# B of the scans loaded by DMA, three PSUM banks each for heads and decays, weight fold moved to chunks 3 and 4

## The chip, the cores and the metric

The kernel runs on one core of a Trainium2 chip. The metric is the device time of one execution in microseconds. A core has a matrix engine (PE), a vector engine (DVE), a scalar engine (ACT), a general engine (POOL) and a queue engine (SP) that here issues all DMAs. Each runs its own instruction stream in order, and they meet only at semaphores. SBUF is the working memory, PSUM holds 8 banks of 128x512 float32; PE writes only to PSUM, and POOL works on SBUF only.

## The reference, cut to what matters

Four layers run one after the other on x (2 batches, 1024 tokens, 256 columns). Layer 0 is a Mamba layer and layer 1 has two state space scans (one forward, one backward in time); layers 2 and 3 are attention layers, which the change doesn't touch. A scan does, for each of 512 channels and 16 states:

```
dA = exp(dt[:, :, None] * A)
h  = h * dA + (dt * u)[:, :, None] * B[:, None, :]      # along the 1024 tokens
y  = einsum('bdn,bn->bd', h, C)
```

dt comes from a softplus, and dt, B and C are products of u with a weight of 96 columns (64 for dt, 16 for B, 16 for C). In layer 1 the input of a scan is a product of two weights without a nonlinearity between them, `x Wz Wc`; the kernel multiplies Wz and Wc once and calls that the fold (a weight part and a bias part, for each of the two scans).

## The kernel before, in words

The scans are cut into 12 chunks (`WORK`, NK = 12) of 512 tokens: chunks 0 to 3 are layer 0 (two batches, two halves), chunks 4 to 11 layer 1 (forward pair, backward pair, for each batch). The second chunk of a pair starts from the state that the first left (`second`; its scans read `hlast`). A chunk has 32 steps (`HALVES`): two pairs of 128-channel tiles times 16 states. One step, numbered `at`, is this:

- PE `spread` (L1303): one bf16 matmul copies row n of B to all 128 partitions, into PSUM bank 2 or 3. B stands there as three bf16 parts (`bcs`), which ACT and POOL split (`split_rows`, L1456, L1587, L1015, L1023) and three small DMAs place.
- DVE `load` (L1776): hbuf = w * B, 128x1024, w = dt*u from SBUF and B from PSUM.
- ACT `decays` (L1601): two activations exp(dt*A), one each into PSUM banks 6 and 7.
- DVE `scan` (L1791): two scans of 128x512, with the decays from PSUM and hbuf in SBUF.
- In first chunks, ACT `save` (L1609) keeps the last column of the state.
- SP `load_c` (L873): row n of C from DRAM to all partitions of `cbuf`, 256 KB, three buffers.
- POOL (L1097): hbuf = hbuf * C, 128x1024, both from SBUF. It waits for the scans (in second chunks) or for the save (in first ones).
- PE `add_state` (L1323): two fp32 matmuls with the identity add hbuf to PSUM banks 0 and 1.

hbuf is a ring of four (`RING`), so `load(at)` waits until the sum of step at-4 is done. DVE issues load(at+1) and then scan(at); PE runs two steps behind.

Beside these steps each engine prepares the next chunk. A generator `beside(j)` yields slot numbers, and a piece of the work is issued after the step whose number has reached its slot: normalization, turning, projections (`from_x`, L1215), convolution, `low_rank` (L1239), the dt product (L1246), softplus on ACT, dt + log and dt*u on POOL (`scan_inputs`, L1028, L1031, eight instructions of 128x512 per chunk), in layer 0 the convolution of one tile on POOL (L976 to L982), in layer 1 norm and skip on POOL (five instructions of 128x1024), gates and residual sums on DVE. All matmul groups of this side work ("heads") go in the order of the list `GROUPS` through two PSUM banks, 4 and 5: `begin` waits until the group two before it has been taken. The fold (L1169, L1177) runs at the end of chunks 1 and 2, from slot 26 on, each of its weight groups in one piece, and ACT takes it out at slot 30 (L1523).

SP's stream interleaves all this in order: the C loads, and at slot 25 of a chunk `spread_inputs` for the next one, which waits for the split parts. At slot 6 of chunk 0 SP loads the weights of layer 1 (3968 KB), and at slot 4 of chunk 11 those of layers 2 and 3.

Of the kernel before, what the change touches and what calls it, by code (L numbers as in the profile page):

```python
# [31 lines left out]
RING = 4  # L32
CRING = 3
# [49 lines left out]
EP = KE - 1  # L83
NK = len(WORK)
# [12 lines left out]
def prologue_groups(k):  # L97
    c = WORK[k]
    names = [("xT", 2)] if k in FRESH else []
    if c.layer == 0:  # L100
        names += [("xi", 4), ("z", 4), ("cv", EP)]
# [8 lines left out]
for _j in range(NK + 1):  # L110
    if _j == 0:
        GROUPS += [("ada", 1, i) for i in range(len(ADA_PIECES[1]))]
    _next = prologue_groups(_j + 1) if _j + 1 < NK else []
    _early = KD if _next and WORK[_j + 1].layer == 0 else 0
    GROUPS += _next[:_early]
    if _j - 1 in GATED:
        GROUPS += [("out", _j - 1, i) for i in range(2)]
    GROUPS += _next[_early:]
    if _j in (1, 2):
        GROUPS += [("fold", _j - 1, i) for i in range(1 + KD)]  # L120
# [35 lines left out]
def build(nc, x, cond_t, cols_in, rows_in, ada_w, ada_b, w0, w1, wdt, w23, mask2_row, mask2_col, mask3_row, mask3_col,  # L156
          out):
    ctx = ExitStack()
    with ctx:
# [19 lines left out]
        bcs = sb("bcs", [3 * 2 * NS, SEQ], BF16)  # L179
        ident = sb("ident", [P, P])  # L180
        pick = sb("pick", [3 * NS, NS], BF16)
        heads = sb("heads", [P, P])
        diag_d = sb("diag_d", [P, KE, P])
# [23 lines left out]
        scr_c = nc.dram_tensor("scr_c", [NK, NS, TC], F32)  # L207
# [55 lines left out]
        b_raw = wl23_flat[RANK:RANK + NS, 1536:2048]  # L263
        b_parts = [wl23_flat[RANK:RANK + NS, 3072 + n * 256:3328 + n * 256].bitcast(BF16) for n in range(3)]
# [5 lines left out]

        bc_raw, bc_rest = hflat[RANK:XP, 0:SEQ], hflat[RANK:XP, SEQ:2 * SEQ]
# [22 lines left out]
        def group_bank(key):  # L294
            return psum[:, 4 + G[key] % 2, :]
# [19 lines left out]
        b_hi, b_rest, b_mid, b_low = sem("b_hi"), sem("b_rest"), sem("b_mid"), sem("b_low")  # L315
        b_placed, c_stored, ld_c = sem("b_placed"), sem("c_stored"), [sem(f"ld_c{n}") for n in range(CRING)]
        exp_ready, log_ready, dt_ready, w_ready = sem("exp_ready"), sem("log_ready"), sem("dt_ready"), sem("w_ready")
        diag_ready, conv_diag_ready, out_weights_ready = sem("diag_ready"), sem("conv_diag_ready"), sem("out_weights_ready")
        bcast, dbu, decay = sem("bcast"), sem("dbu"), sem("decay")
# [522 lines left out]
        def _(sp):  # L842
# [23 lines left out]
            def load_c(at):  # L866
                k, h = divmod(at, HALVES)
                n = h % NS
                if h == 0:
                    sp.wait_ge(c_stored, 16 * (k + 1))  # L870
                if at >= CRING:
                    sp.wait_ge(weighed, at - CRING + 1)
                sp.dma_start(cbuf[:, at % CRING, :], scr_c[k, n:n + 1, :].to_broadcast([P, TC])).then_inc(ld_c[at % CRING], 16)  # L873
# [12 lines left out]
            def beside(j):  # L886
# [9 lines left out]
                if j == NK - 1:  # L896
                    yield 4
                    sp.wait_ge(w_ready, KE * NK)
                    sp.wait_ge(out_weights_ready, 2 * BATCH)
                    sp.wait_ge(b_placed, 48 * NK)  # L900
                    sp.wait_ge(c_stored, 16 * NK)
# [24 lines left out]
            for b in range(BATCH):  # L926
                for n in range(3):
                    at = 2 * NS * n + b * NS
                    sp.dma_start(scr_mask[b, n:n + 1, :], bcs[at:at + 1, :]).then_inc(mask_stored, 16)
            sp.wait_ge(mask_stored, 48 * BATCH)  # L930
            spread_inputs(0)
            for j in range(NK):
# [17 lines left out]
        def _(pool):  # L950
# [55 lines left out]
            def scan_inputs(k):  # L1006

                dt, w = dts[k % 2], ws[k % 2]
                late = WORK[k].layer
                yield 21 + late  # L1010
                if k:
                    pool.wait_ge(weighed, HALVES * (k - 1) + 22 + late)
                pool.wait_ge(b_hi, k + 1)
                pool.wait_ge(taken_act, taken(G["xp", k, 0]))
                pool.tensor_tensor(b_raw, b_raw, b_parts[0], ALU.subtract).then_inc(b_rest, 1)  # L1015
                pool.wait_ge(b_rest, k + 1)
                yield 23 + late
                if k:
                    pool.wait_ge(weighed, HALVES * (k - 1) + 24 + late)
                pool.wait_ge(b_mid, k + 1)  # L1020
                if k:
                    pool.wait_ge(b_placed, 48 * k)
                pool.tensor_tensor(b_parts[2], b_raw, b_parts[1], ALU.subtract).then_inc(b_low, 1)  # L1023
                pool.wait_ge(b_low, k + 1)
                for e in range(KE):
                    yield 24 + late + 2 * e
                    pool.wait_ge(log_ready, k * KE + e + 1)
                    pool.tensor_tensor(dt[:, e, :], dt[:, e, :], w[:, e, :], ALU.add).then_inc(dt_ready, 1)  # L1028
                    yield 25 + late + 2 * e
# [30 lines left out]
            pool.memset(pick[:, :], 0.0).then_inc(made, 1)  # L1060
# [3 lines left out]
            pool.wait_ge(made, 5)  # L1064
            pool.affine_select(out=ident[:, :], in_=ident[:, :], compare_op=ALU.not_equal, fill=1.0, base=0,
                               pattern=[[-1, P]], channel_multiplier=1).then_inc(made, 1)
            for part in range(3):
                pool.affine_select(out=pick[:, :], in_=pick[:, :], compare_op=ALU.not_equal, fill=1.0,
                                   base=-NS * part, pattern=[[-1, NS]], channel_multiplier=1).then_inc(made, 1)
                pool.wait_ge(made, 7 + part)  # L1070
# [3 lines left out]
            pool.wait_ge(made, 10)  # L1074
            pool.affine_select(out=by_head, in_=by_head, compare_op=ALU.is_ge, fill=0.0, base=HD - 1,
                               pattern=[[HD, P // HD], [0, HD]], channel_multiplier=-1).then_inc(made, 1)
            pool.wait_ge(made, 11)
# [27 lines left out]
        def _(pe):  # L1105
# [57 lines left out]
            def fold(d):  # L1163
# [3 lines left out]
                for m in range(KE):  # L1167
# [5 lines left out]
                    yield 26 + m  # L1173
                for m in range(KD):
# [3 lines left out]
                    last.then_inc(grouped, 1)  # L1178
                    yield 29 + m
# [69 lines left out]
            def beside(j):  # L1249

                k = j + 1
                if j == 0:
                    yield from conditioning(1)
                early = k < NK and WORK[k].layer == 0
# [8 lines left out]
                c = WORK[k]  # L1263
                if k in FRESH and not early:
                    yield 12
                    turn(k)
                if c.layer == 0:
                    for e in range(KE):
                        yield 8 + e
                        from_x("xi", k, e, w_in, e * P)  # L1270
                    for e in range(KE):
                        yield 12 + e
                        from_x("z", k, e, w_in, DI + e * P)
                    for e in range(EP):
                        for n in convolve(k, e):
                            yield 15 + 2 * e
                    yield 21
# [11 lines left out]
                for e in range(KE):  # L1289
                    yield 22 + c.layer + 2 * e  # L1290
                    steps_of(k, e)
                if j in (1, 2):
                    yield from fold(j - 1)

            def spread(at):

                k, h = divmod(at, HALVES)
                n = h % NS
                if at >= 2:
                    pe.wait_ge(dbu, at - 1)  # L1300
                if h == 0:
                    pe.wait_ge(b_placed, 48 * (k + 1))
                pe.matmul(psum[:, 2 + at % 2, :], pick[:, n:n + 1].to_broadcast([3 * NS, P]),  # L1303
                          bcs[0:3 * NS, k % 2 * TC:(k % 2 + 1) * TC], start=True, stop=True).then_inc(bcast, 1)
# [30 lines left out]
            for at in range(2):  # L1335
                spread(at)
# [18 lines left out]
        def _(act):  # L1355
# [93 lines left out]
            def split_rows(k):  # L1449
# [476 lines left out]
```

## Time and profile before

| what | value |
|---|---|
| median of 3 runs | 2417.23 us (2413.66 to 2427.77) |
| the profiled execution | 2424.35 us, its span 2422.6 us |
| busy: PE, DVE, ACT, POOL | 1977.2, 1931.8, 1214.5, 1162.7 us |
| chain that ended last: PE, DVE, POOL, issue | 44%, 25%, 12%, 10% |
| the scans' stage (first load to last gate) | about 75.7 to 1662.3 us of the span |
| DMA over the span | 146.90 MB, mean 61 GB/s |

Busy is the time in which an engine executes. A group of instructions is named by its line in the kernel and by what it writes and reads; "idle before" is the time its engine stood still just before them, with what ended it. In a timeline, instructions of one engine that overlap in their pipeline have starts that lie closer than their durations; the distance of starts is then what an instruction costs.

### The profile page before, as it was taken

To read this page: it belongs to the slowest core of one execution; us is meant where nothing else is said; L and a number is where in the kernel's file an instruction comes from. 1 tells how busy PE (TensorE), PEld (TensorE's weight loads), DVE (VectorE), ACT (ScalarE), POOL (GpSimd) and SP (SyncE) were. 2 spreads that over 40 slices of the span, in tenths; PEclk is the share of its full clock that TensorE was granted. 3 is DMA by queue.
4 is the path that set the end of the run, shared out by engine and by line. 5 is a ranking of instruction groups with operands and counts; after the bars stand their busy time and mean duration, and the time that the engine had idled before them with its cause. 6 is when DMAs were issued, how large, how long until landed. Compare 5 with 4: busy or idle time off the path is not lost.

```text
span 2422.6 us, 19179 instructions
## 1 busy us (share of the span) xinstructions
PE 1977.2 (82%) x5976; PEld 795.8 (33%) x5976; DVE 1931.8 (80%) x2217; ACT 1214.5 (50%) x2149; POOL 1162.7 (48%) x585
## 2 busy tenths in 40 slices
PE   6788888987978888878787979875665798999984
PEld 2232334433333233333332323323553323333323
DVE  1568886869898989899999899996666798888815
ACT  3436453454545455645545555532442336666673
POOL 1558575767777858677878686763001100000000
PEclk9789998989999999999999999998977769999997
DMA  5132121111222212222212222321000832231001
GB/s 191 50 119 65 58 61 46 62 57 60 67 66 68 74 62 77 64 61 66 73 63 75 69 68 70 128 75 44 0 1 24 141 70 29 28 42 14 2 1 35
DMA packets 78666, 146.90 MB, mean 61 GB/s; under 512 B 11774, under 2 KB 16574, under 8 KB 78028
## 3 DMA queue, kind: packets, MB, share of 16 engines
q1 hardware_dynamic: 78564, 145.68, 21.5%
q8 instruction: 47, 0.77, 0.1%
q14 instruction: 55, 0.45, 0.1%
HBM read 136.04 MB, written 9.01 MB: 60 GB/s over the span
## 4 chain that ended last, share of the span: by engine, by line
PE 44%; DVE 25%; POOL 12%; issue 10%; ACT 7%; DMA 1%; SPq 0%; DVEq 0%; POOLq 0%; ACTq 0%
PE psum L1323 12%; DVE hbuf L1791 10%; POOL hbuf L1097 9%; DVE hbuf L1776 5%; PE psum L561 5%; PE psum L1215 4%; PE psum L527 4%; PE psum L547 4%; DVE gain L765 3%; PE psum L1140 3%; PE psum L1239 2%; PE psum L1128 2%; PE psum L1223 1%; PE psum L1303 1%; PE psum L1191 1%
## 5 line engine op out<-in xcount | busy, mean ns | idle before, releaser
L1097 POOL TENSOR_TENSOR hbuf<-hbuf,cbuf 128x1024 f32<-128x1024 f32 x384 | 904.6, 2359 | 455.6 <-ACT hlast L1609 216.9
L1323 PE MATMUL psum<-hbuf,ident 128*128 128x512 f32 x1536 | 810.5, 653 | 184.2 <-POOL hbuf L1097 183.8
L1601 ACT ACTIVATE psum<-slots,cols 128x512 f32<-128x512 f32 x768 | 524.9, 685 | 514.1 <-DVE hbuf L1791 512.4
L1776 DVE TENSOR_TENSOR hbuf<-slots,psum 128x1024 f32<-128x1024 f32 x384 | 460.2, 1199 | 168.6 <-PE psum L1323 118.0
L1791 DVE TENSOR_TENSOR_SCAN hbuf<-psum,hlast,hbuf 128x512 f32<-128x512 f32 x384 | 470.1, 1265 | 28.3 <-ACT psum L1601 28.2
L1791 DVE TENSOR_TENSOR_SCAN hbuf<-psum,hbuf 128x512 f32<-128x512 f32 x384 | 447.1, 1204 | 33.6 <-ACT psum L1601 33.4
L1323 PEld LDWEIGHTS psum<-hbuf,ident 128*128 128x128 f32 x1536 | 277.7, 200 | 518.6 <-POOL hbuf L1097 259.2
L765 DVE TENSOR_REDUCE gain<-psum 128x1 f32<-128x512 f32 x512 | 314.4, 680 | 47.8 <-PE psum L527 47.6
L527 PE MATMUL psum<-slots 99*128 99x512 bf16 x512 | 214.7, 424 | 23.5 <-DVE gain L777 12.7
L547 PE MATMUL psum<-slots 102*128 102x512 bf16 x512 | 194.2, 387 | 6.4 <-ACT xn_flat L669 1.7
L1303 PE MATMUL psum<-bcs,pick 48*128 48x512 bf16 x384 | 153.3, 400 | 43.8 <-DVE hbuf L1776 41.0
L669 ACT ACTIVATE slots<-psum 128x512 f32<-128x512 f32 x256 | 133.7, 623 | 106.8 <-PE psum L547 106.8
L459 POOL COPY wl<-hbuf 128x512 f32<-128x512 f32 x8 | 4.9, 616 | 352.8 <-PE psum L561 352.7
L1303 PEld LDWEIGHTS psum<-bcs,pick 48*128 48x128 bf16 x384 | 36.1, 94 | 315.9 <-issue 161.2
L669 ACT ACTIVATE xn_flat<-psum 128x512 f32<-128x512 f32 x128 | 70.3, 606 | 81.0 <-PE psum L547 80.9
L547 PEld LDWEIGHTS psum<-slots 102*128 102x128 bf16 x512 | 49.3, 98 | 141.1 <-issue 50.2
L440 POOL MEMSET slots<- 6x12288 f32 x1 | 10.3, 10334 | 175.2 <-DVE xt L693 175.2
L1215 PE MATMUL psum<-slots,wl 128*128 128x512 f32 x192 | 91.4, 606 | 0.0
L527 PEld LDWEIGHTS psum<-slots 99*128 99x128 bf16 x512 | 51.2, 100 | 100.9 <-DVE gain L765 61.5
L561 PE MATMUL psum<-slots,wl 128*32 128x512 f32 x512 | 67.8, 651 | 7.5 <-issue 7.5
L669 ACT ACTIVATE wl<-psum 128x512 f32<-128x512 f32 x128 | 70.8, 622 | 3.6 <-PE psum L547 3.5
L1191 PE MATMUL psum<-w_gated,slots 128*128 128x256 f32 x256 | 63.7, 396 | 10.0 <-ACT slots L1438 8.6
(248 smaller groups left out, 2080.2 us busy)
## 6 DMA issues: line engine op xcount, KB each, us to landing
cbuf<-scr_c SPq DMA_DIRECT2D x384, 256.0 KB, 3.1
slots<-scr_qk SPq DMA_DIRECT2D x96, 128.0 KB
scr_qk<-slots SPq DMA_DIRECT2D x8, 512.0 KB, 12.8
wl<-in_w SPq DMA_DIRECT2D x1, 3968.0 KB, 12.4
wl<-in_ada_w SPq DMA_DIRECT2D x1, 3584.0 KB
rows<-in_rows_in SPq DMA_DIRECT2D x3, 896.0 KB, 6.2
xt<-in_x SPq DMA_DIRECT2D x2, 1024.0 KB, 12.9
wl<-in_w SPq DMA_DIRECT2D x2, 1024.0 KB, 9.4
```

Of the source, the lines that this page charges most:

```text
L527: pe.matmul(psum[:, 4 + n % 4, :], st[0:K_MAX, 0, h, i * P:(i + 1) * P], st[0:K_MAX, 1, h, half * 512:half * 512 + 512], start=True, stop= ...
L547: pe.matmul(psum[:, 1 + n % 3, :], st[0:K_EXP, 1, h, i * P:(i + 1) * P], st[0:K_EXP, 0, h, a * 512:a * 512 + 512], start=True, stop=True). ...
L561: last = pe.matmul(psum[h * 32:h * 32 + 32, 0, :], v_quad[job % 2][:, ip * 2 + il, h, :], probs[g % 2][h][:, il * 512:il * 512 + 512], sta ...
L669: act.activation(probs[g % 2][h][:, il * 512:il * 512 + 512], psum[:, 1 + n % 3, :], ACT.Exp).then_inc(exped, 1)
L765: dve.tensor_reduce(half_max[:, n % 2, at:at + 1], psum[:, 4 + n % 4, :], AX.X, ALU.max).then_inc(maxed, 1)
L1097: pool.tensor_tensor(hs, hs, cbuf[:, at % CRING:at % CRING + 1, :].to_broadcast([P, 2, TC]), ALU.mult).then_inc(weighed, 1)
L1215: last = pe.matmul(ps, w[:, m, at:at + P], src[:, m, :], start=m == 0, stop=m == KD - 1)
L1303: pe.matmul(psum[:, 2 + at % 2, :], pick[:, n:n + 1].to_broadcast([3 * NS, P]), bcs[0:3 * NS, k % 2 * TC:(k % 2 + 1) * TC], start=True, st ...
L1323: last = pe.matmul(psum[:, q, :], ident[:, :], hbuf[:, at % RING, q, :], start=False, stop=n == NS - 1, skip_group_check=True)
L1601: act.activation(psum[:, 6 + q, :], dts[k % 2][:, e, :], ACT.Exp, scale=coefficient(WORK[k], e, n)).then_inc(decay, 1)
L1776: dve.tensor_tensor(hbuf[:, at % RING, :, :], ws[k % 2][:, 2 * p:2 * p + 2, :], psum[:, 2 + at % 2:3 + at % 2, :].to_broadcast([P, 2, TC]) ...
L1791: dve.tensor_tensor_scan(hs, psum[:, 6 + q, way], hs, hlast[:, e, n:n + 1] if c.second else 0.0, ALU.mult, ALU.add).then_inc(scanned, 1)
```

## The change

- `spread`, `pick`, `bcs` and the split into three parts go: 384 matmuls, 12 times two ACT and two POOL instructions, 36 small DMAs. Instead B and C are stored together (`rows_out`, `scr_bc`), and SP loads each row of B as it does C: `load_b`, 384 DMAs of 256 KB into `bbuf`, two buffers, each waiting until the DVE load two before it has been done. The DVE `load` now reads w and B both from SBUF.
- The two banks that B held are given away: heads rotate over three banks (`GRING`), decays over three (`DRING`).
- The fold moves to chunks 3 and 4: the bias at slots 0 to 4, the weights from slot 7 on, two matmuls at a slot.
- In layer 0 the convolution's matmuls come before those of z; ACT and POOL slots move by one or a few.
- `diag_d` and the parts of the mask get other memory, so the weights of layers 2 and 3 are loaded at slot 22 of chunk 11.

```diff
-RING = 4
-CRING = 3
+RING, BRING, CRING = 4, 2, 3
+GRING, DRING = 3, 3
 ...
         def group_bank(key):
-            return psum[:, 4 + G[key] % 2, :]
+            return psum[:, Y + G[key] % GRING, :]
+
+        def decay_bank(i):
+            return psum[:, Y + GRING + i % DRING, :]
 ...
+            def load_b(at):
+                k, h = divmod(at, HALVES)
+                n = h % NS
+                if h == 0:
+                    sp.wait_ge(bc_stored, 16 * (k + 1))
+                if at >= BRING:
+                    sp.wait_ge(dbu, at - BRING + 1)
+                sp.dma_start(bbuf[:, at % BRING, :], scr_bc[k, n:n + 1, :].to_broadcast([P, TC])).then_inc(ld_b[at % BRING], 16)
 
             def spread_inputs(k):
                 sp.wait_ge(taken_act, taken(G["xp", k, 0]))
-                sp.dma_start(scr_c[k], xp_out[RANK + NS:XP, :]).then_inc(c_stored, 16)
-                sp.wait_ge(b_hi, k + 1)
-                sp.wait_ge(b_mid, k + 1)
-                sp.wait_ge(b_low, k + 1)
-                if k >= 2:
-                    sp.wait_ge(bcast, HALVES * (k - 1))
-                for n in range(3):
-                    sp.dma_start(bcs[n * NS:(n + 1) * NS, k % 2 * TC:(k % 2 + 1) * TC], b_parts[n]).then_inc(b_placed, 16)
+                sp.dma_start(scr_bc[k], xp_out[RANK:XP, :]).then_inc(bc_stored, 16)
 ...
                 if j == NK - 1:
-                    yield 4
+                    yield 22
+                    sp.wait_ge(summed, HALVES * j + NS + 1)
 ...
                 for h in range(HALVES):
-                    load_c(j * HALVES + h)
+                    at = j * HALVES + h
+                    if at + BRING - 1 < TOTAL:
+                        load_b(at + BRING - 1)
+                    load_c(at)
                     side.up_to(h)
 ...
             def begin(*key):
                 n = G[key]
-                if n >= 2:
-                    pe.wait_ge(taken_dve if BY_DVE[n - 2] else taken_act, taken(n - 2))
+                if n >= GRING:
+                    pe.wait_ge(taken_dve if BY_DVE[n - GRING] else taken_act, taken(n - GRING))
 ...
+            def fold_weights(d):
+
                 for m in range(KD):
                     ps = begin("fold", d, 1 + m)
                     for k in range(KE):
                         last = pe.matmul(ps, wz1[:, k, m * P:(m + 1) * P], wc1[:, d, k, :], start=k == 0, stop=k == KE - 1)
-                    last.then_inc(grouped, 1)
-                    yield 29 + m
+                        if k % 2:
+                            if k == KE - 1:
+                                last.then_inc(grouped, 1)
+                            yield 7 + 2 * m + k // 2 + 1
 ...
                 for h in range(HALVES):
                     at = j * HALVES + h
-                    if at + 2 < TOTAL:
-                        spread(at + 2)
                     if at >= 2:
                         add_state(at - 2)
                     side.up_to(h)
 ...
-                if 2 * at + q >= 2:
-                    act.wait_ge(scanned, 2 * at + q - 1)
-                act.activation(psum[:, 6 + q, :], dts[k % 2][:, e, :], ACT.Exp, scale=coefficient(WORK[k], e, n)).then_inc(decay, 1)
+                if 2 * at + q >= DRING:
+                    act.wait_ge(scanned, 2 * at + q - DRING + 1)
+                act.activation(decay_bank(2 * at + q), dts[k % 2][:, e, :], ACT.Exp, scale=coefficient(WORK[k], e, n)).then_inc(decay, 1)
 ...
-                dve.wait_ge(bcast, at + 1)
+                dve.wait_ge(ld_b[at % BRING], 16 * (at // BRING + 1))
                 if at >= RING:
                     dve.wait_ge(summed, at - RING + 1)
                 dve.tensor_tensor(hbuf[:, at % RING, :, :], ws[k % 2][:, 2 * p:2 * p + 2, :],
-                                  psum[:, 2 + at % 2:3 + at % 2, :].to_broadcast([P, 2, TC]), ALU.mult).then_inc(dbu, 1)
+                                  bbuf[:, at % BRING:at % BRING + 1, :].to_broadcast([P, 2, TC]), ALU.mult).then_inc(dbu, 1)
```

## Rows read from the trace of the kernel before

**Rows 1.** Busy per stretch of chunks 1, 3 and 6, and the sum over all 12.
```profile
237.70:389.30 151.60, 135.00 (x331) 57.79 (x329) 118.08 (x110) 72.62 (x113) 97.33 (x51) 0.93 0.19 58
...
540.60:671.80 131.20, 105.05 (x237) 40.27 (x238) 122.61 (x122) 64.75 (x105) 96.16 (x46) 0.92 0.21 63
...
924.20:1043.50 119.30, 101.49 (x224) 36.32 (x223) 109.33 (x98) 67.83 (x127) 86.63 (x42) 0.99 0.23 71
...
sum 1586.60, PE 1328.83 PEld 504.39 DVE 1380.16 ACT 806.41 POOL 1123.08; mean PE 110.74 PEld 42.03 DVE 115.01 ACT 67.20 POOL 93.59
```
Columns: stretch, length, busy of PE, PEld, DVE, ACT, POOL; granted clock; DMA share; GB/s.

**Rows 2.** The page's costliest groups: busy, mean ns, idle before and its releaser.
```profile
L1097 POOL TENSOR_TENSOR hbuf<-hbuf,cbuf 128x1024 f32<-128x1024 f32 x384 | 904.6, 2359 | 455.6 <-ACT hlast L1609 216.9
L1323 PE MATMUL psum<-hbuf,ident 128*128 128x512 f32 x1536 | 810.5, 653 | 184.2 <-POOL hbuf L1097 183.8
...
L1776 DVE TENSOR_TENSOR hbuf<-slots,psum 128x1024 f32<-128x1024 f32 x384 | 460.2, 1199 | 168.6 <-PE psum L1323 118.0
L1791 DVE TENSOR_TENSOR_SCAN hbuf<-psum,hlast,hbuf 128x512 f32<-128x512 f32 x384 | 470.1, 1265 | 28.3 <-ACT psum L1601 28.2
L1791 DVE TENSOR_TENSOR_SCAN hbuf<-psum,hbuf 128x512 f32<-128x512 f32 x384 | 447.1, 1204 | 33.6 <-ACT psum L1601 33.4
...
L1303 PE MATMUL psum<-bcs,pick 48*128 48x512 bf16 x384 | 153.3, 400 | 43.8 <-DVE hbuf L1776 41.0
```

**Rows 3.** Waits of DVE: us in total, times, the longest.
```profile
DVE hbuf L1776 <- PE psum L1323: 118.0, 70, 11.4
DVE hbuf L1791 <- ACT psum L1601: 61.6, 28, 4.1
```

**Rows 4.** Timeline of one steady step in chunk 11 (start, duration, instruction).
```profile
1600.44 1.19 DVE L1776 TENSOR_TENSOR hbuf<-slots,psum 128x1024 f32<-128x1024 f32 x1
...
1600.66 2.36 POOL L1097 TENSOR_TENSOR hbuf<-hbuf,cbuf 128x1024 f32<-128x1024 f32 x1 [1.13 <-DVE hbuf L1791]
1601.55 2.45 DVE L1791 TENSOR_TENSOR_SCAN hbuf<-psum,hlast,hbuf 128x512 f32<-128x512 f32 x2
...
1603.92 1.19 DVE L1776 TENSOR_TENSOR hbuf<-slots,psum 128x1024 f32<-128x1024 f32 x1
```

**Rows 5.** Timeline of DVE, then of POOL, near 543 us.
```profile
543.02 0.83 DVE L1676 SCALAR_TENSOR_TENSOR gain<-wl,rows 128x256 f32<-128x256 f32 x1
543.78 2.56 DVE L1677 SCALAR_TENSOR_TENSOR shift<-wl,rows 128x256 f32<-128x256 f32 x1
...
543.54 2.52 POOL L1097 TENSOR_TENSOR hbuf<-hbuf,cbuf 128x1024 f32<-128x1024 f32 x1
```

**Rows 6.** The same near 114 us.
```profile
113.51 1.99 DVE L1729 TENSOR_TENSOR slots<-slots 2x1792 f32<-2x1792 f32 x1
...
113.98 3.73 POOL L1097 TENSOR_TENSOR hbuf<-hbuf,cbuf 128x1024 f32<-128x1024 f32 x1 [3.43 <-ACT hlast L1609]
```

**Rows 7.** Durations of L1676 (after 1793 us) and L1688: ns min/median/max.
```profile
L1676 DVE SCALAR_TENSOR_TENSOR gain<-ada,rows x4: 424/425/427, 1793.0 to 2390.1; 128x256 f32<-128x256 f32 x4
...
L1688 DVE TENSOR_TENSOR hbuf<-hbuf x1: 1217/1217/1217, 15.9 to 15.9; 32x1024 f32<-32x1024 f32 x1
```

**Rows 8.** POOL's side work from 120 to 1580 us, by form.
```profile
L1028 POOL TENSOR_TENSOR slots<-slots 128x512 f32<-128x512 f32 x44 | 56.3, 1279 | 0.0
L1031 POOL TENSOR_TENSOR slots<-slots 128x512 f32<-128x512 f32 x44 | 56.1, 1275 | 0.6
...
L980 POOL TENSOR_SCALAR slots<-xn_flat,cols 128x512 f32<-128x512 f32 x9 | 14.1, 1568 | 0.1
...
L982 POOL TENSOR_TENSOR slots<-slots 128x512 f32<-128x512 f32 x9 | 11.4, 1269 | 0.1
...
L1000 POOL TENSOR_TENSOR xn_flat<-xn_flat,rows 128x1024 f32<-128x1024 f32 x4 | 9.5, 2370 | 0.0
```

**Rows 9.** SP's loads of C (L873), all 384: issue to landing.
```profile
DMA to landing us min/median/max: 3.0/3.1/15.6
```

**Rows 10.** Timeline of PE at the end of chunk 1.
```profile
374.32 8.04 PE L1177 MATMUL psum<-wl 128*128 128x512 f32 x16
```

More of the change, by code:

```diff
@@ L83 @@
 EP = KE - 1
+FOLDS = BATCH * CHUNKS - 1
 NK = len(WORK)
@@ L113 @@
     _next = prologue_groups(_j + 1) if _j + 1 < NK else []
+    _fold = [("fold", _j - FOLDS, i) for i in range(1 + KD)] if _j - FOLDS in (0, 1) else []
+    GROUPS += _fold[:1]
     _early = KD if _next and WORK[_j + 1].layer == 0 else 0
@@ L117 @@
         GROUPS += [("out", _j - 1, i) for i in range(2)]
-    GROUPS += _next[_early:]
-    if _j in (1, 2):
-        GROUPS += [("fold", _j - 1, i) for i in range(1 + KD)]
+    GROUPS += _fold[1:] + _next[_early:]
 G = {key: n for n, key in enumerate(GROUPS)}
@@ L928, in _ @@
                     at = 2 * NS * n + b * NS
-                    sp.dma_start(scr_mask[b, n:n + 1, :], bcs[at:at + 1, :]).then_inc(mask_stored, 16)
+                    sp.dma_start(scr_mask[b, n:n + 1, :], mask_parts[at:at + 1, :]).then_inc(mask_stored, 16)
             sp.wait_ge(mask_stored, 48 * BATCH)
             spread_inputs(0)
+            for at in range(BRING - 1):
+                load_b(at)
             for j in range(NK):
@@ L1253, in beside @@
                     yield from conditioning(1)
+                d = j - FOLDS
+                if d in (0, 1):
+                    yield 0
+                    yield from fold_bias(d)
                 early = k < NK and WORK[k].layer == 0
@@ L1263, in beside @@
                 c = WORK[k]
+                if d in (0, 1):
+                    yield 7
+                    yield from fold_weights(d)
                 if k in FRESH and not early:
@@ L1289, in beside @@
                 for e in range(KE):
-                    yield 22 + c.layer + 2 * e
+                    yield 23 + 2 * e
                     steps_of(k, e)
[L1292 to L1304, printed above, removed]
             def add_state(at):
@@ L1551, in beside @@
                     yield from normalize(k, 0, x1, own_rows(k))
+                    if j - FOLDS in (0, 1):
+                        yield 4
+                        folded_bias(j - FOLDS)
                     yield 8
                     yield from normalize(k, 1, xn1, x1)
+                    if j - FOLDS in (0, 1):
+                        yield 12
+                        folded_weights(j - FOLDS)
                     yield 13
                     turned_out(k)
-                if k in GATED:
-                    for e in range(KE):
-                        yield 13 + e if c.layer == 0 else 9 + 2 * e
-                        act.activation(zs[k % 2][:, e, :], take("z", k, e), ACT.Identity,
-                                       **({"bias": cols[:, C_BX + e:C_BX + e + 1]} if c.layer else {})).then_inc(taken_act, 1)
                 if c.layer == 0:
@@ L1564, in beside @@
                     for e in range(EP):
-                        yield (16, 18, 20)[e]
+                        yield 13 + 2 * e
                         act.activation(ws[k % 2][:, e, :], take("cv", k, e), ACT.Identity,
                                        bias=cols[:, C_CONVB + e:C_CONVB + e + 1]).then_inc(taken_act, 1)
-                    yield 20
+                if k in GATED:
+                    if k == 1:
+                        act.wait_ge(mask_stored, 48 * BATCH)
+                    for e in range(KE):
+                        yield 18 + e if c.layer == 0 else 9 + 2 * e
+                        act.activation(zs[k % 2][:, e, :], take("z", k, e), ACT.Identity,
+                                       **({"bias": cols[:, C_BX + e:C_BX + e + 1]} if c.layer else {})).then_inc(taken_act, 1)
+                if c.layer == 0:
+                    yield 21
                     silus(k)
```

116 lines of the change are left out of this document (41 added, 75 removed).

## The prediction

> **What bounds the kernel now.** I read the page first. Its slices show that the scans take two thirds of the time and that DVE, PE and POOL are all busy there, so the share of an engine doesn't name the limit. The second view is the busy time by chunk: the 12 chunks last 1586.6 us, DVE works 1380.2 of them, PE 1328.8, POOL 1123.1 [rows 1]. The reader should see that the DVE column is nearly even (118, 123, 109 us) and the lengths are not: chunk 1 has 33.5 us of idle DVE, chunk 3 8.6, chunk 6 10.0. DVE is thus the floor, and 206 us in all are what other engines make it wait. The third view is the groups and DVE's waits [rows 2, 3]: 118.0 us for `summed` from PE (70 waits) and 61.6 us for decays from ACT (28 waits). The fourth is one steady step [rows 4]. DVE runs load, scan, scan without a gap in 3.48 us (1600.44 to 1603.92), of which the load takes 1.11 from start to start. POOL starts its multiply 0.22 us after the load's recorded start, beside it, and then idles 1.13 us. In a first chunk a scan is 0.061 us shorter [rows 2], the step 3.36.
>
> **What the edits remove.** (a) The spreads: 384 PE matmuls, 153.3 us busy [rows 2]. None is on DVE's path by itself, but PE is late 70 times. In layer 0's chunks PE is busy 135 of 151.6 us [rows 1] and loses 384/12 x 0.40 = 12.8. The fold's weights, 8.04 us in a row on PE [rows 10], stand before a state sum and stall DVE's ring; in pieces and in chunks 3 and 4 they don't. Third bank for heads: PE blocks less on ACT. Bounds for the 118.0 us: none goes, or all. I take 68 gone, near the middle, because the long waits lie in chunks 0 to 2. (b) The third decay bank lets ACT run one scan further ahead, so each of 28 waits shrinks by up to one scan, 1.2 us: at most 33.6, at least 0; I take 30. (c) The split of B: it is off DVE's path except before the first load, some 2 us. Its POOL instructions lie in time that POOL has idle (455.6 us, rows 2). Sum of (a) to (c): -68 - 30 - 2 = -100 us.
>
> **What they add: DVE and POOL shut each other out.** The load today reads one operand from SBUF and one from PSUM. After the change it reads two from SBUF. The trace has such DVE instructions beside POOL's. L1676 takes 0.42 us in the attention layers [rows 7], but 0.83 at 543.02, and L1677, right behind it, 2.56: it began at 543.78 and ended at 546.34, 0.28 us after POOL's multiply ended at 546.06 [rows 5]. The other way round, POOL's multiply took 3.73 instead of 2.36 when L1729 ran: that ended at 115.50, and the multiply at 117.71, 2.21 later [rows 6]. It is again 2.21 after L1676's end (543.85 to 546.06, rows 5). So whoever is second waits for the first to end. Alone, a load from SBUF and SBUF costs what it does now: 1.217 us against 1.199 for this size [rows 7, 2].
>
> The Trainium skill says the same as a rule, in "SBUF — State Buffer", section "Who interferes with whom": a DVE instruction with two SBUF inputs contends with a GpSimd instruction that reads SBUF, by an exclusive lock held for the whole instruction, while one with at most one SBUF input doesn't. By that rule today's load is free of it and the new one isn't. The trace agrees in both: 3.73 against 2.36 us, and a steady multiply of 2.36 beside today's load.
>
> What it costs, step by step:
> - A plain step. The load is issued straight behind the scan on its own engine, POOL has to hear of the scan first (0.22 us later, rows 4), so the load goes first. POOL ends 2.21 us after it: 1.11 + 2.21 = 3.32 us, just under 3.48 and 3.36. A plain step costs nothing, with 0.16 or 0.04 us to spare, 0.10 in the mean.
> - POOL's side work has no room left. 88 instructions of scan_inputs (112.4 us), 18 of the convolution (25.5) and 23 of 128x1024 (20 for norm and skip, 3 for gated weights, 2.37 each, 54.4) [rows 8] make 192.3 us in 129 instructions. Less 129 x (0.04 pipelined + 0.10 spare) = 18 they push the next load by 174 us. Bounds: 0 if all falls beside DVE's own side work and its remaining waits, 192 if none does. DVE has 4 to 10 us of such work in a chunk; I let a third be absorbed and take +116.
> - The order is lost at each late load. A load held up by more than 0.22 us finds the multiply already started and waits up to 2.21 us; before, the multiply ran beside it. Of 70 late loads [rows 3] I keep 30, at half of 2.21, about 1.2 us: +36. Bounds: 0, and 70 x 2.21 = 155. POOL's later end also shortens PE's cover for `summed` by about 1.1 us, which is why not more of the 118 go.
>
> **The DMAs.** load_b(at+2) is issued when load(at) has ended and is needed at the start of load(at+2): 2 x 3.48 - 1.11 = 5.85 us later, against 3.1 us to landing [rows 9]. It is queued on SP behind load_c, which waits for POOL's multiply three steps back; that has ended by then. So it is hidden while landing stays under 5.8. It isn't where big loads are ahead of it: at slot 6 of chunk 0 a C load took up to 15.6 us [rows 9]. DVE used to run on with B in PSUM until the ring of four was full, two or three steps; now it stops at once: +8. The loads for layers 2 and 3, now at slot 22, do this again: +6. Bounds 0 and 30 together. The fold in chunks 3 and 4, the swapped order of z and convolution, and the later slots I cost at nothing: PE is busy 105 of 131 us in chunk 3 [rows 1], and this cover becomes larger where DVE is slowed. If it is gone the fold costs its 8 us twice. Layers 2 and 3 are unchanged.
>
> **The sum.** -100 + 116 + 36 + 14 = +66 us. The profiled execution would be 2424.35 + 66 = 2490. It is 7 us above the median of the runs, so for the time I take 2417.23 + 66 = 2483.
>
> **Rivals.**
> - *Free ports.* The exclusion doesn't bite on this shape (B is read with a repeated dimension), or so short that it hides. For it: all rows of exclusion are of narrow instructions. Against it: the wait ended with POOL's in both directions. Then -100 + 14 = -86: 2331, faster.
> - *Tight alternation.* The exclusion holds, but POOL's side work falls into stalls that DVE has anyway. The sum of both is then the limit: POOL 1123 - 25 for the split - 19 of pipelining, plus 384 x 1.11 = 426, is 1505 us; with 24 of start-up stalls in chunk 0 and some 35 of loss at chunk edges 1564 against 1587: 2394. The speed that DVE's 206 us of idle time could give is cut off. Against it: side work sits at slots 25 to 32, the stalls at 17 to 24 and in layer 0.
> - *B starves.* Broadcast traffic doubles; with two buffers a step can't be shorter than (landing + load)/2. If landing goes from 3.1 to 6.5 us, that is (6.5 + 1.2)/2 = 3.85 against 3.42, about +0.4 x 384 = +160 on top of the gains, partly beside the exclusion: 2585. For it: 15.6 once. Against: DMA share is only 0.2 [rows 1].
> - *POOL goes first in every step.* Then a step is 2.35 + 1.11 + 2.37 = 5.83 us, +2.35 x 384 = +900: 3320. The 0.22 us of lead speak against it; it decides if the load waits for its B in each step.
>
> **How the numbers follow.** Chances: forecast 0.52, free ports 0.13, tight alternation 0.17, B starves 0.14, POOL first 0.04. Half a per cent, about what a measurement of this kernel tells from no change, is 12 us: 2405 to 2429. Faster: 0.13 + 0.11 of the alternation = 0.24; same: 0.06 of it and 0.02 of the forecast = 0.08; slower 0.68. The forecast's own range, from the bounds of side work and order, is 2420 to 2550; with the alternation, and starving up to a moderate amount, 2380 to 2590, which leaves out free ports, POOL first and the far end of starving.
>
> **What would show it.** The multiply's mean rises from 2359 ns to over 3000, with its excess equal to the load beside it, and the load's mean from 1199 to 1500 or more with a maximum near 3.4 us; both stay at 2.36 and 1.2 if the ports are free. POOL's idle time before the multiply falls far below 455.6. The step in chunk 11 stays 3.48. Steps with scan_inputs take about 4.5 us. DVE's wait on ACT's decays falls from 61.6 to about 30, that on PE to about 50. Starving would show as DVE waiting on bbuf in most steps. I am wrong if the side-work chunks (3, 4, 7, 8) don't get longer than they were while chunks 1 and 2 get shorter.

## The result, and the profile after

The changed kernel takes 2504.12 us (median, 2492.07 to 2511.84) against 2417.53 us: the ratio is 1.0347, with a 95% interval of 1.0294 to 1.0400, so it is slower by 87 us. The profiled execution has a span of 2490.4 us against 2422.6, 67.8 more. The four executions of the changed kernel lie 20 us apart, and the granted clock of PE falls as their time rises (0.895 at 2492 us, 0.892 at 2501, 0.887 at 2507, 0.886 at 2512); what comes first no run here shows.

The costliest groups of the changed kernel, on its page; they answer to [rows 2]:

```profile
L1084 POOL TENSOR_TENSOR hbuf<-hbuf,cbuf 128x1024 f32<-128x1024 f32 x384 | 1117.0, 2911 | 282.9 <-ACT hlast L1595 144.5
L1310 PE MATMUL psum<-hbuf,ident 128*128 128x512 f32 x1536 | 848.5, 683 | 406.4 <-POOL hbuf L1084 406.0
L1762 DVE TENSOR_TENSOR hbuf<-slots,bbuf 128x1024 f32<-128x1024 f32 x384 | 626.2, 1631 | 104.5 <-POOL slots L1023 49.1
...
L1777 DVE TENSOR_TENSOR_SCAN hbuf<-psum,hlast,hbuf 128x512 f32<-128x512 f32 x384 | 469.9, 1263 | 13.9 <-ACT psum L1587 13.9
L1777 DVE TENSOR_TENSOR_SCAN hbuf<-psum,hbuf 128x512 f32<-128x512 f32 x384 | 446.6, 1202 | 12.8 <-ACT psum L1587 12.8
```

Two groups have become much longer, and they are the two that now both read two operands from SBUF: DVE's load (L1762) from 1199 to 1631 ns, POOL's multiply (L1084) from 2359 to 2911 ns. The scans, which read the decays from PSUM, have not changed. PE's state sums (L1310) take 683 ns against 653, at a mean granted clock of 0.895 against 0.914, but they can't be where the time goes: DVE waits for them less than before. PE itself now waits 406 us for POOL instead of 184. DVE's waits, which answer to [rows 3]:

```profile
DVE hbuf L1762 <- PE psum L1310: 32.7, 40, 3.9
DVE hbuf L1777 <- ACT psum L1587: 26.7, 17, 3.7
DVE slots L1785 <- PE psum L1310: 25.5, 11, 10.0
DVE hbuf L1762 <- DMA bbuf<-scr_bc: 21.7, 2, 14.7
```

The idle time that the change was to remove did go: 118.0 to 32.7 us for PE, 61.6 to 26.7 for ACT. Against it stand 166.0 us more in the load (626.2 - 460.2), 21.7 for B, and 11.1 more at the gates (L1785, 14.4 before). That is -85.3 - 34.9 + 166.0 + 21.7 + 11.1 = +78.6 us on DVE. The scans' stage, from the first load to the end of the last gate, grew from 1589.9 us (75.8 to 1665.7 of the span) to 1666.3 (74.6 to 1741.0), 76.4 more. The account closes within a few us.

The plain step of chunk 11, DVE first, then POOL (timeline; see [rows 4]):

```profile
1690.44 1.20 DVE L1762 TENSOR_TENSOR hbuf<-slots,bbuf 128x1024 f32<-128x1024 f32 x1
1691.56 2.45 DVE L1777 TENSOR_TENSOR_SCAN hbuf<-psum,hlast,hbuf 128x512 f32<-128x512 f32 x2
1693.93 1.20 DVE L1762 TENSOR_TENSOR hbuf<-slots,bbuf 128x1024 f32<-128x1024 f32 x1
```
```profile
1690.66 3.18 POOL L1084 TENSOR_TENSOR hbuf<-hbuf,cbuf 128x1024 f32<-128x1024 f32 x1 [0.31 <-DVE hbuf L1777]
```

The step still takes 3.49 us. The multiply starts, by its record, beside the load, but ends 2.20 us after the load's end (1691.64 to 1693.84), just before the next load. It has 0.09 us to spare. Where POOL has side work, a step at the end of chunk 8 looks like this (POOL, then DVE):

```profile
1339.94 2.33 POOL L1084 TENSOR_TENSOR hbuf<-hbuf,cbuf 128x1024 f32<-128x1024 f32 x1
1342.24 2.24 POOL L1020 TENSOR_TENSOR slots<-slots 128x512 f32<-128x512 f32 x1
1344.45 2.33 POOL L1084 TENSOR_TENSOR hbuf<-hbuf,cbuf 128x1024 f32<-128x1024 f32 x1
```
```profile
1341.03 2.33 DVE L1762 TENSOR_TENSOR hbuf<-slots,bbuf 128x1024 f32<-128x1024 f32 x1
1343.29 2.32 DVE L1777 TENSOR_TENSOR_SCAN hbuf<-psum,hbuf 128x512 f32<-128x512 f32 x2
```

The three go one at a time, multiply, load, side work, and the period is 4.51 us (1339.94 to 1344.45) instead of 3.36. DVE's load is recorded with 2.33 us, but it ends 1.09 us after the multiply's end; POOL's dt + log (L1020) has 2.24 us instead of 1.28 and ends 1.12 us after the load's end. Each record holds the wait for the one before.

By chunk, the stretches that answer to [rows 1] are these (chunks 1, 3, 6 and the sum of 12):

```profile
237.90:378.00 140.10, 110.28 (x252) 45.33 (x250) 135.60 (x110) 68.81 (x105) 121.27 (x49) 0.96 0.41 122
...
521.30:667.90 146.60, 113.26 (x260) 49.12 (x259) 142.32 (x123) 64.17 (x109) 122.51 (x47) 0.88 0.38 117
...
941.80:1062.70 120.90, 93.18 (x193) 34.58 (x193) 116.60 (x99) 64.54 (x125) 104.73 (x40) 0.97 0.46 138
...
sum 1661.00, PE 1225.47 PEld 486.45 DVE 1540.46 ACT 771.36 POOL 1372.47; mean PE 102.12 PEld 40.54 DVE 128.37 ACT 64.28 POOL 114.37
```

Chunk 1, where DVE had 33.5 us of idle time to lose, got shorter (151.6 to 140.1). Chunk 3, with norm, skip and scan_inputs on POOL, got longer (131.2 to 146.6). Chunk 6 has only scan_inputs on POOL and hardly changed (119.3 to 120.9). (The sum of 1661.0 starts at 79.0 us, 4.4 us after the first load.)

Side work on POOL is not all of it. Chunk 11 has next to none, and still, from its first gate to the last (1550.48 to 1664.47 before, 1608.79 to 1739.73 after), it grew by 17 us. 7 of them are a wait for B, and 8 are four loads that found the multiply already started. Two of these were 0.29 us late for a state sum. The other two were late for nothing: they stood behind a residual sum on their own engine, and the multiply went in between. The next lines are DVE's residual sum and load, then POOL's multiply:

```profile
1626.24 0.67 DVE L1750 TENSOR_TENSOR xt<-psum,xt 128x512 f32<-128x512 f32 x1
1626.82 3.07 DVE L1762 TENSOR_TENSOR hbuf<-slots,bbuf 128x1024 f32<-128x1024 f32 x1
```
```profile
1626.47 2.35 POOL L1084 TENSOR_TENSOR hbuf<-hbuf,cbuf 128x1024 f32<-128x1024 f32 x1 [0.29 <-DVE hbuf L1777]
```

Counting the 384 loads one by one in the timeline, they last 165 us over 1.20 each. 54 of these are in the 40 loads that had waited for a state sum, 16 in 13 loads that stood behind other work of DVE without waiting, and the other 95 nearly all in loads right behind a scan, most of them in steps like the last one shown, where side work has made POOL late.

Two waits for B are long, and both stand behind big loads:

```profile
132.02 1.22 DVE L1762 TENSOR_TENSOR hbuf<-slots,bbuf 128x1024 f32<-128x1024 f32 x1 [14.71 <-DMA bbuf<-scr_bc]
...
1704.52 1.23 DVE L1762 TENSOR_TENSOR hbuf<-slots,bbuf 128x1024 f32<-128x1024 f32 x1 [7.03 <-DMA bbuf<-scr_bc]
```

### The profile page after: what moved, and what is told of

The parts are those of the page before. It is cut to its first block, busy times and chain, and to the rows that moved or that the text cites. A ratio compares the mean times of both kernels' runs of the same rounds, so it can differ in the third digit from the quotient of the medians.

```text
span 2490.4 us, 18636 instructions
## 1 busy us (share of the span) xinstructions
PE 1866.8 (75%) x5592; PEld 771.0 (31%) x5592; DVE 2096.3 (84%) x2217; ACT 1182.3 (47%) x2125; POOL 1413.4 (57%) x557
## 4 chain that ended last, share of the span: by engine, by line
DVE 33%; PE 30%; POOL 16%; issue 12%; ACT 7%; DMA 2%; SPq 0%; DVEq 0%; POOLq 0%; ACTq 0%
DVE hbuf L1777 16%; POOL hbuf L1084 12%; PE psum L1310 7%; DVE hbuf L1762 7%; PE psum L564 5%; PE psum L530 4%; PE psum L550 4%; DVE gain L768 3%; PE psum L1207 2%; PE psum L1127 2%; ACT psum L1587 2%; POOL slots L1023 1%; PE psum L1115 1%; DMA bbuf<-scr_bc 1%; PE psum L1231 1%
## 5 line engine op out<-in xcount | busy, mean ns | idle before, releaser
L1084 POOL TENSOR_TENSOR hbuf<-hbuf,cbuf 128x1024 f32<-128x1024 f32 x384 | 1117.0, 2911 | 282.9 <-ACT hlast L1595 144.5
L1310 PE MATMUL psum<-hbuf,ident 128*128 128x512 f32 x1536 | 848.5, 683 | 406.4 <-POOL hbuf L1084 406.0
L1762 DVE TENSOR_TENSOR hbuf<-slots,bbuf 128x1024 f32<-128x1024 f32 x384 | 626.2, 1631 | 104.5 <-POOL slots L1023 49.1
L1587 ACT ACTIVATE psum<-slots,cols 128x512 f32<-128x512 f32 x768 | 516.8, 682 | 364.4 <-DVE hbuf L1777 364.1
L1310 PEld LDWEIGHTS psum<-hbuf,ident 128*128 128x128 f32 x1536 | 295.1, 208 | 908.0 <-POOL hbuf L1084 662.3
L1595 ACT ACTIVATE hlast<-hbuf 128x2 f32<-128x2 f32 x192 | 39.5, 206 | 360.2 <-DVE hbuf L1777 360.2
L1020 POOL TENSOR_TENSOR slots<-slots 128x512 f32<-128x512 f32 x48 | 85.1, 1774 | 22.1 <-ACT slots L1459 22.1
L1023 POOL TENSOR_TENSOR slots<-slots 128x512 f32<-128x512 f32 x48 | 80.2, 1672 | 1.2
```

Source lines behind the costliest of these rows:

```text
L1023: pool.tensor_tensor(w[:, e, :], dt[:, e, :], u_now[:, e, :], ALU.mult).then_inc(w_ready, 1)
L1084: pool.tensor_tensor(hs, hs, cbuf[:, at % CRING:at % CRING + 1, :].to_broadcast([P, 2, TC]), ALU.mult).then_inc(weighed, 1)
L1310: last = pe.matmul(psum[:, q, :], ident[:, :], hbuf[:, at % RING, q, :], start=False, stop=n == NS - 1, skip_group_check=True)
L1587: act.activation(decay_bank(2 * at + q), dts[k % 2][:, e, :], ACT.Exp, scale=coefficient(WORK[k], e, n)).then_inc(decay, 1)
L1762: dve.tensor_tensor(hbuf[:, at % RING, :, :], ws[k % 2][:, 2 * p:2 * p + 2, :], bbuf[:, at % BRING:at % BRING + 1, :].to_broadcast([P, 2, ...
```

## The experiments

The theory is that DVE's load, once it has both operands in SBUF, and POOL's SBUF instructions exclude each other, and that this is the loss, but for the term of the DMAs. The rivals are the doubled DMA traffic and the waiting for B, and the moved slots and fold.

**The operand alone, in the changed kernel.** The first run frees a bank, the second lets the load read it:

```diff
-GRING, DRING = 3, 3
+GRING, DRING = 2, 3
```
```diff
-                                  bbuf[:, at % BRING:at % BRING + 1, :].to_broadcast([P, 2, TC]), ALU.mult).then_inc(dbu, 1)
+                                  psum[:, 7:8, :].to_broadcast([P, 2, TC]), ALU.mult).then_inc(dbu, 1)
```

> The changed kernel with two banks for heads instead of three; bank 7 stays unused. It is the partner of the next run. Exclusion theory (DVE's load and POOL's SBUF work shut each other out, and that is the whole loss): about the changed kernel's time, within 15 us of 2504, since PE idles 406 us for POOL anyway. A rival, that the third head bank carries much of what was gained on PE: 30 us or more slower than the changed kernel.

> The same, but the load multiplies by a constant that stands in PSUM bank 7 instead of by B in SBUF; it still waits for each DMA of B, and all DMAs stay. B is left out of the result. Exclusion theory: the load's mean falls from 1631 to about 1200 ns, POOL's multiply from 2911 to 2360, and the time falls by 100 us or more below a1, to about 2380: below the kernel before. Rival, DMA traffic and waiting for B: the time stays within 20 us of a1. Rival, moved slots and fold cost the time: the same, unchanged.

Measured: 2515.9 us (2513.35 to 2519.35), ratio to before 1.0415 (1.0388 to 1.0442), and 2333.6 us (2324.47 to 2339.03), ratio 0.9647 (0.9608 to 0.9686). One operand is worth 182 us, with the same DMAs, waits and slots. The page of the second run:

```profile
L1084 POOL TENSOR_TENSOR hbuf<-hbuf,cbuf 128x1024 f32<-128x1024 f32 x384 | 904.4, 2358 | 402.7 <-DVE hbuf L1777 203.6
...
L1762 DVE TENSOR_TENSOR hbuf<-slots,psum 128x1024 f32<-128x1024 f32 x384 | 459.2, 1196 | 104.7 <-POOL slots L1023 48.5
```

Both are back at their old durations. Neither rival can be the loss: all that they name is still in this run, and it is 83 us faster than the kernel before. The exclusion also doesn't shorten DVE's wait for PE: that is 54.9 us in the first run and 34.2 in the second.

**The operand alone, in the kernel before.**

```diff
-                dve.tensor_tensor(hbuf[:, at % RING, :, :], ws[k % 2][:, 2 * p:2 * p + 2, :],
-                                  psum[:, 2 + at % 2:3 + at % 2, :].to_broadcast([P, 2, TC]), ALU.mult).then_inc(dbu, 1)
+                dve.tensor_tensor(hbuf[:, at % RING, :, :].rearrange("p e (a t) -> p (e a) t", a=2),
+                                  ws[k % 2][:, 2 * p:2 * p + 2, :].rearrange("p e (a t) -> p (e a) t", a=2),
+                                  bfix[:, :, :].to_broadcast([P, 4, TC // 2]), ALU.mult).then_inc(dbu, 1)
```

> The kernel before with a single edit: the load multiplies by a constant tile in SBUF (256 columns, read four times over) instead of by B in PSUM. The spreads on PE and all waits stay, and no DMA is added. B is left out of the result. Exclusion theory: slower than before by 130 to 190 us (my terms 116 + 36 for side work and lost order, with none of the gains), load mean near 1600 ns, multiply near 2900. Rivals (DMA, slots): no change from before.

Measured: 2581.0 us, ratio 1.0680 (1.0653 to 1.0708), +164 us. The loss is there without a single added DMA:

```profile
L1098 POOL TENSOR_TENSOR hbuf<-hbuf,cbuf 128x1024 f32<-128x1024 f32 x384 | 1084.0, 2825 | 352.1 <-ACT hlast L1610 182.5
...
L1777 DVE TENSOR_TENSOR hbuf<-slots,bfix 128x1024 f32<-128x1024 f32 x384 | 613.9, 1599 | 160.3 <-PE psum L1324 126.3
```

**The fold alone.** The edit is the fold's part of the change (list of groups, PE and ACT slots), on the kernel before. Of its diff this is the call on PE alone:

```diff
-                if j in (1, 2):
-                    yield from fold(j - 1)
...
+                if d in (0, 1):
+                    yield 7
+                    yield from fold_weights(d)
```

> The kernel before with the fold moved to chunks 3 and 4, in pieces, and nothing else. My term: chunks 1 and 2 lose the stalls at their ends, some 20 us, and chunks 3 and 4 hide it: 2395 to 2405. Rival, that it costs its 8 us twice in chunks 3 and 4: no change within 10 us. If the fold is what slowed the changed kernel's chunks 3 and 4 (15 and 10 us longer), this run is slower there.

Measured: 2407.8 us, ratio 0.9967 (0.9949 to 0.9985): 9 us faster, less than I expected and clear of zero. Its trace shows why. From the first load of a chunk to that of the next, chunks 1 and 2 are 12 and 11 us shorter (151.5 to 139.4, 151.4 to 140.4), but chunks 3 and 4 each 5 us longer (131.1 to 136.3, 128.6 to 133.5). So in pieces the fold is not free there. In the changed kernel it doesn't stand out: chunks 3 and 4 grew by 15.4 and 10.2 us, and chunks 7 and 8, which have the same kinds of work without the fold, by 13.5 and 12.1, in sum the same 25.6.

**Side work and order.** The first run narrows POOL's scan_inputs, the second makes every multiply wait for the load two steps on:

```diff
-                    pool.tensor_tensor(dt[:, e, :], dt[:, e, :], w[:, e, :], ALU.add).then_inc(dt_ready, 1)
+                    pool.tensor_tensor(dt[:, e, 0:1], dt[:, e, 0:1], w[:, e, 0:1], ALU.add).then_inc(dt_ready, 1)
...
-                    pool.tensor_tensor(w[:, e, :], dt[:, e, :], u_now[:, e, :], ALU.mult).then_inc(w_ready, 1)
+                    pool.tensor_tensor(w[:, e, 0:1], dt[:, e, 0:1], u_now[:, e, 0:1], ALU.mult).then_inc(w_ready, 1)
```
```diff
+                    pool.wait_ge(dbu, min(at + 3, TOTAL))
                     hs = hbuf[:, at % RING, :, :]
```

> The changed kernel with POOL's eight scan_inputs instructions per chunk (dt + log, dt * u) cut to one column of 512; their number, order and waits stay. That part of the computation is left out. If side work on POOL is what pushes the loads (my term: 129 instructions, 174 us before absorption, 116 after), these 96 instructions, 112 of the 192 us, should give back about 60% of it: 60 to 95 us, so 2410 to 2445, with the steps at slots 25 to 32 back at 3.4 to 3.5 us instead of 4.5. Rival, that the loss is the plain steps or the loads that come late (order lost): less than 30 us come back.

> The changed kernel with one wait more: POOL's multiply of step at also waits until the DVE load of step at+2 is done, so that a load never finds a multiply already started that it could have gone ahead of. If the lost order costs its own term (36 us in my sum), this gains 15 to 40 us against 2504: 2465 to 2490. If that term is nothing, or POOL's waiting costs as much as it saves, the time stays within 12 us or grows.

Measured: 2416.1 us (2406.19 to 2426.32) and 2513.4 us (2509.5 to 2518.64). The narrowed side work gives back 88 us by the medians and 72 by the two profiled executions (2490.4 to 2418.2), of 112 in the stage (88 of the 96 instructions; the others run before the first load). That is 64 to 78%, in the upper part of what I expected; it doesn't tell two thirds from four fifths. The loads that had waited for a state sum are as costly as before, 55 us over 1.20 each in 32 loads, so this is a cost beside the side work; the excess of the others falls from 111 to 48 us.

The forced order gives nothing in the whole. In its profile the loads are a little shorter, and the waits for PE take it back:

```profile
L1763 DVE TENSOR_TENSOR hbuf<-slots,bbuf 128x1024 f32<-128x1024 f32 x384 | 595.2, 1550 | 138.0 <-PE psum L1311 65.7
```

31.0 us less in the load (626.2 to 595.2), 33.0 more for the sums (32.7 to 65.7) and 12.1 more for decays (26.7 to 38.8). But the run doesn't show that the order costs nothing, for the added wait has a price of its own. A plain step of chunk 11, DVE, then POOL:

```profile
1672.82 1.31 DVE L1763 TENSOR_TENSOR hbuf<-slots,bbuf 128x1024 f32<-128x1024 f32 x1
1674.05 2.45 DVE L1778 TENSOR_TENSOR_SCAN hbuf<-psum,hlast,hbuf 128x512 f32<-128x512 f32 x2
1676.42 1.31 DVE L1763 TENSOR_TENSOR hbuf<-slots,bbuf 128x1024 f32<-128x1024 f32 x1
```
```profile
1674.30 2.35 POOL L1085 TENSOR_TENSOR hbuf<-hbuf,cbuf 128x1024 f32<-128x1024 f32 x1 [1.25 <-DVE hbuf L1763]
```

The multiply now starts 0.17 us after the load's end and reaches into the next load, and the step takes 3.60 us instead of 3.49 (in first chunks instead of 3.37). In some 200 such steps that is about 35 us, an estimate from these steps. The loads that had waited for a sum, on the other hand, lose 41 of their 54 us. The two nearly cancel: a lost order does cost, and this way of keeping it costs as much.

**PE and the banks.** Two runs stand on the kernel in which only the fold is moved (2408 us). One leaves out the spreads, and its load multiplies by a constant in PSUM and doesn't wait for B; the other gives B one bank and the decays three, and issues each spread behind the state sum (both cut to the main lines):

```diff
-                    if at + 2 < TOTAL:
-                        spread(at + 2)
```
```diff
-                pe.matmul(psum[:, 2 + at % 2, :], pick[:, n:n + 1].to_broadcast([3 * NS, P]),
+                pe.matmul(psum[:, 2, :], pick[:, n:n + 1].to_broadcast([3 * NS, P]),
...
+            return psum[:, 5 + i % 3, :]
```

> The kernel with the fold moved (2408), two banks each as before, but without the 384 spread matmuls: the load reads a constant that stands in PSUM banks 2 and 3. B is left out of the result. It measures what the spreads on PE cost by themselves. If my PE term (68 us, most of it the spreads) is right, 2340 to 2365, with DVE's wait for the state sums down from 103 to about 40 us. If the third banks brought the gain instead, it stays within 15 us of 2408.

> A way round the exclusion: the kernel with the fold moved (b2, 2408), B still spread by PE into PSUM, but into one bank (the spread two steps on waits for the next load and is issued after the state sum), and the bank won goes to the decays (three). One ACT group of chunk 0 is moved behind the normalization. Load stays 1.2 us, multiply 2.36. The third decay bank is worth some 30 us of DVE's 61.8 us of waiting: 2375 to 2395, unless the spread behind the state sum makes B late, then DVE waits on L1303's successor and the time is at or above 2408.

Measured: 2365.0 us (2362.93 to 2366.71) without the spreads, 43 us below the kernel with the fold moved: they do cost time on PE. The time is at the edge of what I expected, but the wait for the state sums fell only from 102.8 to 71.3 us, not to 40. And 2415.6 us (2403.36 to 2420.4) with one B bank, a miss: no gain. Its waits show why.

```profile
DVE hbuf L1796 <- PE psum L1317: 122.8, 82, 11.6
DVE hbuf L1811 <- ACT psum L1621: 62.2, 26, 4.2
```

B is now what comes late from PE (the spread is L1317 there), and the wait for decays has not moved at all (62.2, with the fold moved alone 61.8), although they have three banks.

**A way round.** B comes by DMA as in the changed kernel, heads have two banks, and ACT copies each row into PSUM, from where the load reads it (SP's next load of B now waits for this copy):

```diff
+            def copy_b(at):
+                act.wait_ge(ld_b[at % BRING], 16 * (at // BRING + 1))
+                if at:
+                    act.wait_ge(dbu, at)
+                act.activation(psum[:, 7, :], bbuf[:, at % BRING, :], ACT.Identity).then_inc(b_in, 1)
```

Three variants follow: the odd bank to the heads (`GRING, DRING = 3, 2`), the big loads of weights in pieces (of which those of layer 1 are shown), and both.

```diff
-                    sp.dma_start(wl1[:, 0:NW1], w1).then_inc(ld_w1, 16)
+                    for n in range(8):
+                        at = slice(n * NW1 // 8, (n + 1) * NW1 // 8)
+                        sp.dma_start(wl1[:, at], w1[:, at]).then_inc(ld_w1, 16)
+                        yield 7 + n
```

> A second way round: the changed kernel with two banks for heads; B comes by DMA, and ACT copies each row from bbuf into PSUM bank 7, from where the load reads it (384 more ACT instructions of 128x512, about 0.6 us, 230 us in all on an engine busy 47%). Exclusion theory: load 1.2 us, multiply 2.36, and the time near the run with a constant in PSUM (2334) plus what ACT's new work delays the decays: 2340 to 2400. If ACT is late with decays or copies in every step, 2420 or more.

> The kernel in which ACT copies B into PSUM (2356), with the odd bank given to the heads (three) instead of the decays (two). If the third decay bank is worth my 30 us, it is slower by 20 to 40 us: 2375 to 2395. If the one-bank run was right that it is worth nothing, within 10 us of 2356, or faster where heads need it more.

> The kernel in which ACT copies B (2356), with the weights of layer 1 loaded in eight pieces between steps 6 and 14 of chunk 0 and those of layers 2 and 3 in four pieces from slot 23 of chunk 11. If B's loads queue behind the big ones (my term 14 us, 21.7 measured in two waits), these waits go: 2335 to 2345. If the pieces hold up each load of B by as much as they spread out, no change within 5 us.

> Both of the last two edits on the kernel in which ACT copies B: heads three and decays two, and the weights in pieces. The two gains (10 and 14 us against 2356) lie in different places, the steps with matmul groups and chunks 0 and 11, so they should add: 2325 to 2337, the fastest of all. If they overlap, 2340.

| kernel | median us | ratio to before (interval) |
|---|---|---|
| ACT copies B | 2355.7 | 0.9730 (0.9707 to 0.9753) |
| heads 3, decays 2 | 2345.2 | 0.9689 (0.9662 to 0.9715) |
| weights in pieces | 2341.9 | 0.9681 (0.9661 to 0.9700) |
| both | 2323.5 | 0.9611 (0.9589 to 0.9632) |

The last is the fastest of all, 3.9% below the kernel before and 7% below the changed one. It is 8 us faster than the sum of both gains would make it (2331). Its load and multiply are undisturbed:

```profile
L1090 POOL TENSOR_TENSOR hbuf<-hbuf,cbuf 128x1024 f32<-128x1024 f32 x384 | 905.1, 2360 | 387.5 <-DVE hbuf L1794 196.0
...
L1779 DVE TENSOR_TENSOR hbuf<-slots,psum 128x1024 f32<-128x1024 f32 x384 | 460.0, 1198 | 137.4 <-ACT psum L1600 124.3
```

The 384 copies cost 22 us of the kernel's time against a constant in PSUM (2355.7 to 2333.6).

## Why the prediction was right, point by point

The forecast was 2483 and slower, by +66 us; measured are 2504 and +87, +68 in the profiled execution. The mechanism is shown from both sides: taking the second SBUF operand out of the changed kernel gives 182 us, putting it into the kernel before costs 164. By terms:

- *Exclusion*, forecast +116 for side work and +36 for lost order, 152 in all; DVE's load grew by 166. The mechanism is borne out, and the split was off: by the count of loads above, lost order costs about 70 us and side work about 95. I had kept 30 late loads at 1.2 us; there are 40 that waited for a sum, at 1.36, and 13 more, at 1.25, that came behind other work of DVE. In chunk 11 a load that was 0.29 us late took 3.28 us:

```profile
1661.86 3.28 DVE L1762 TENSOR_TENSOR hbuf<-slots,bbuf 128x1024 f32<-128x1024 f32 x1 [0.29 <-PE psum L1310]
```

  The other way to lose the order, with no wait at all (3.07 us behind a residual sum, above), was missing from my list. The multiply's mean was to rise above 3000 ns and is 2911.
- *PE*, forecast -68; DVE's wait fell by 85 (118.0 to 32.7). The fold moved alone takes 15.2 off it, leaving out the spreads 31.5 more, to 71.3; in run time these are 9 and 43 us. The rest I can't assign. The third head bank takes it from 54.9 to 32.7 in the changed kernel, about 12 us by the medians (2515.9 to 2504.1, intervals that overlap); the moved slots were not run alone.
- *Fold*, costed at nothing in chunks 3 and 4. That was wrong for the kernel before, where it costs 5 us in each; in the changed kernel it doesn't stand out.
- *Third decay bank*, forecast -30; the wait fell by 35. The number came out, the reason isn't borne out. Three banks without the rest of the change leave the wait at 62 us, and the odd bank is worth 10 us more with the heads. My guess is that a bank one scan ahead is too little where ACT stands still for `low_rank` (4.74 us in a row at 636.67 us before); no run shows this. What lowered the wait stays open: it is 56.5 us without the spreads and 39.7 in the changed kernel with the constant in PSUM, which differ in the decay bank, the split of B, the slots and the DMAs. No run gives the changed kernel two decay banks and nothing else. So this term is right by luck as far as the runs go.
- *The gains together*, forecast -100 and with the DMAs -86: the two waits fell by 120, and the changed kernel without the exclusion is 83 us faster than the one before (2334; my rival of free ports said 2331).
- *DMAs*, forecast +14; two waits of 14.7 and 7.0 us, and 14 us gained once the weights come in pieces. Otherwise B is on time: its loads land 3.3 us after the issue, against 5.85 of cover. The rival "B starves" is out.
- *Plain steps*, forecast to cost nothing with the multiply ending 2.21 us after the load: 3.49 us and 2.20.
- Of the 21 us between forecast and median, 12 lie between the profiled execution, the fastest (2492), and the median; for the profiled execution I had said 2490. That it came within 2 us is luck in part: the terms were off by up to 34 us, and not all one way.

## What to carry to other kernels

Before an operand moves from PSUM to SBUF, look at who else reads SBUF beside that instruction: on DVE the second SBUF operand is the one that costs, and it costs POOL's whole instruction, not its own longer read. Count the two engines' exclusive time per period, 1.11 + 2.21 us against 3.48 here, then add the side work of POOL, because that no longer fits, and a part of POOL's instruction for each time that DVE comes to its load late, be it for a wait or for other work of its own. A term that comes out right may still have the wrong cause; one bank given to another ring put it in doubt. And a run that forces an order pays for its own wait: look at its plain steps before you call the order worthless.

## What the runs showed of the hardware

- The exclusion takes effect at once in both orders, for a load with a repeated operand too: each waits for the end of the other, and then works at its own speed (2.20 us for the multiply, against 2.21 in [rows 5, 6]). One operand in the other memory is worth 182 us. The Trainium skill states that a vector instruction with both inputs in SBUF contends with a GpSimd instruction that reads SBUF, by an exclusive lock, in "SBUF — State Buffer", section "Who interferes with whom"; the trace agrees, with 2.33 us for a load behind a multiply and 3.18 for a multiply behind a load.
- An ACT copy of 128x512 from SBUF to PSUM takes 0.60 us. The kernel in which ACT copies B so takes 2356 us, the one with B spread by PE and the fold moved 2408; they differ in more than this, in the split of B, the slots and the third decay bank.
- All DMA traffic went from 61 to 99 GB/s in the mean, and the landing of a 256 KB broadcast from 3.1 to 3.3 us only. I had left room for much more.
